# The softmax row scaling of a latent attention: a ScalarE copy with a scale in place of a VectorE multiplication

### What is the reference?

```python
scores = jnp.einsum('bhsr,bhlr->bhsl', q_r, k_r)      # 16 heads, 112 queries, 375 keys
attn = jax.nn.softmax(scores, axis=-1)
ctx_c = jnp.einsum('bhsl,bld->bhsd', attn, kv_r)
ctx_lat = jnp.einsum('bhsd,hkd->bhsk', ctx_c, w_kc_kv)
```

### What does the change do?

The multiplication leaves VectorE's queue; VectorE keeps the reciprocal. ScalarE's queue gets a copy with a scale per row, which waits for the reciprocal and stands behind the copy of the transposed tile of the batch element before, ahead of the slot's `after` parts, the high halves of the turned query and the query weight split.

```diff
+                    def normalise(b):
+                        act.wait_ge(rec_ready, ga * B + b + 1)
+                        act.activation(probs[:, b % 2, :], probs[:, b % 2, :], ACT.Copy, scale=prec[:, b:b + 1])\
+                           .then_inc(probs_ready, 1)
+
                     def keep_turned(g, b):
...
                         if g is not None:
                             keep_turned(g, behind)
+                        if a is not None:
+                            normalise(b)
                         for name in after:
                             use(name)
...
                         dve.wait_ge(exp_ready, G + 1)
                         dve.reciprocal(prec[:, b:b + 1], psum_e[:, b:b + 1]).then_inc(rec_ready, 1)
-                        dve.wait_ge(rec_ready, G + 1)
-                        dve.tensor_scalar(probs[:, b % 2, :], probs[:, b % 2, :], prec[:, b:b + 1], None, ALU.mult)\
-                           .then_inc(probs_ready, 1)
```

### Where does the old version spend its time?

The page is one execution under the profiler, slowest core; times in us unless marked ns, Lnnn a source line. Parts: engine busy times, 40 slices in busy tenths (PEclk is TensorE's granted clock), DMA queues, the critical chain, the costliest instruction groups (busy, mean ns, idle before and its releaser), DMA issues.

```text
span 2767.8 us, 40890 instructions
## 1 busy us (share of the span) xinstructions
PE 2461.5 (89%) x13984; PEld 2055.9 (74%) x13984; DVE 1506.8 (54%) x3071; ACT 1054.1 (38%) x2637; POOL 757.6 (27%) x689
## 2 busy tenths in 40 slices
PE   4799999998999969979899999978999999988886
PEld 2677777777877758858689889836777777777665
DVE  4777777776321132353455555655777777762112
ACT  2344444443211115534455555414444444431111
POOL 5443333332200022223211111004444444312002
PEclk7899999998999978979899999978999999989998
DMA  6422222011368830002111101001000000107775
GB/s 185 116 72 72 72 72 72 27 36 33 106 215 286 271 121 1 1 23 76 35 32 35 40 27 40 19 0 36 27 27 27 27 27 27 36 1 251 283 283 198
DMA packets 121212, 230.46 MB, mean 83 GB/s; under 512 B 11019, under 2 KB 62347, under 8 KB 120232
## 3 DMA queue, kind: packets, MB, share of 16 engines
q1 hardware_dynamic: 110084, 193.89, 21.6%
q0 software_dynamic: 11040, 35.40, 4.0%
HBM read 199.37 MB, written 47.19 MB: 89 GB/s over the span
## 4 chain that ended last, share of the span: by engine, by line
PE 59%; DVE 16%; issue 8%; DMA 7%; ACT 4%; POOL 3%; SPq 1%; DVEq 0%; ACTq 0%; POOLq 0%
PE bank L673 30%; PE bank L816 6%; PE bank L947 5%; DVE turned L1564 4%; DMA blk_gu<-in_L_gu 3%; PE bank L804 3%; PE bank L714 2%; PE bank L960 2%; DMA blk_gu<-gu_flat 2%; DVE nmax L1599 2%; DVE qb L1564 2%; DVE x L1542 2%; PE bank L688 1%; ACT sq L1176 1%; DVE ctx_lo L1619 1%
## 5 line engine op out<-in xcount | busy, mean ns | idle before, releaser
L1234 ACT ACTIVATE probs<-bank,nmax 112x375 f32<-112x375 f32 x384 | 220.3, 574 | 550.4 <-DVE nmax L1599 550.4
L816 PEld LDWEIGHTS bank<-probs_t,kv_r 125*128 125x128 f32 x2304 | 309.2, 192 | 59.2 <-issue 51.0
L1987 POOL TENSOR_TENSOR qb<-qb,turned 128x448 f32<-128x448 f32 x192 | 224.1, 1182 | 400.2 <-DVE turned L1564 400.2
L1599 DVE TENSOR_REDUCE nmax<-bank 112x1 f32<-112x375 f32 x384 | 208.3, 543 | 207.0 <-PE bank L673 203.8
L816 PE MATMUL bank<-probs_t,kv_r 125*128 125x112 f32 x2304 | 316.8, 274 | 0.5 <-DVE ctx_lo L1619 0.5
L947 PE MATMUL bank<-xt_blk,blk_gu 128*128 128x128 f32 (+1 forms) x1936 | 232.5, 280 | 51.9 <-DMA blk_gu<-in_L_gu 30.8
L947 PEld LDWEIGHTS bank<-xt_blk,blk_gu 128*128 128x128 f32 (+1 forms) x1936 | 223.2, 190 | 63.1 <-DMA blk_gu<-in_L_gu 37.1
L804 PEld LDWEIGHTS bank<-ident,probs 112*125 112x125 f32 x1152 | 172.9, 188 | 122.5 <-DVE probs L1607 79.8
L1542 DVE TENSOR_TENSOR x<-x,bank 128x448 f32<-128x448 f32 x416 | 249.0, 614 | 18.0 <-PE bank L673 15.1
L1607 DVE TENSOR_SCALAR probs<-probs,prec 112x375 f32<-112x375 f32 x384 | 234.4, 611 | 13.5
L804 PE MATMUL bank<-ident,probs 112*125 112x112 f32 x1152 | 195.9, 279 | 34.3 <-DVE probs L1607 32.2
(11 more groups left out here) (236 smaller groups left out, 5302.0 us busy)
## 6 DMA issues: line engine op xcount, KB each, us to landing
blk_gu<-in_L_gu SPq DMA_DIRECT2D x29, 1024.0 KB, 7.4
blk_gu<-gu_flat SPq DMA_DIRECT2D x21, 1408.0 KB, 8.1
w_vo<-in_L_vo SPq DMA_DIRECT2D x48, 320.0 KB, 2.9
blk_dn<-in_L_dn SPq DMA_DIRECT2D x29, 512.0 KB, 4.0
x_blk<-xg SPq DMA_DIRECT2D x50, 256.0 KB, 7.9
yg<-y_blk POOLq DMA_DIRECT2D x50, 256.0 KB, 5.1
w_q<-in_L_q SPq DMA_DIRECT2D x48, 256.0 KB, 3.2
gu_flat<-in_L_gu SPq DMA_DIRECT2D x22, 512.0 KB, 5.3
```

Source lines behind the costliest of these rows:

```text
L816: mm = pe.matmul(bank[7][:, (b % BH) * S:(b % BH + 1) * S], kv_r[:, b, c, :], probs_t[:, b % 2, c, :], start=(c == 0), stop=(c == KC - 1))
L1234: act.activation(probs[:, b % 2, :], bank[4 + b % 2][0:S, 0:L], ACT.Exp, bias=nmax[:, b:b + 1], scale=1.0, accum_out=psum_e[:, b:b + 1]).t ...
L1599: dve.tensor_reduce(nmax[:, b:b + 1], bank[4 + b % 2][0:S, 0:L], AX_X, ALU.max, negate=True)\
L1987: gp.tensor_tensor(qb[:, c, half(h)], qb[:, c, half(h)], turned[:, c, :], ALU.add)\
```

### How long did it take before?

| what | value |
|---|---|
| time, median of 3 runs (lowest, highest) | 2767.06 us (2761.93, 2769.48) |
| the profiled execution's own time, and its span | 2769.65 us, 2767.8 us |
| busy, share of the span: TensorE matmul, weight load | 89%, 74% |
| busy, share of the span: VectorE, ScalarE, GpSimd | 54%, 38%, 27% |
| the multiplication (L1607) x384: busy, mean, shortest, longest of one | 234.4 us, 611 ns, 414 ns, 1403 ns |
| the exponential (L1234) x384: busy, mean of one | 220.3 us, 574 ns |
| stretch 90 to 560 us (first latent attention): TensorE, VectorE, ScalarE busy | 439.02, 359.51, 220.02 us |
| stretch 1510 to 1700 us (second, without rope) | 187.66, 106.02, 98.22 us |
| stretch 1800 to 2440 us (third) | 580.89, 463.14, 276.78 us |

### Faster or slower?

The kernel now needs 0.83% less time.

| kernel | median (lowest to highest) | ratio to the kernel before, 95% interval |
|---|---|---|
| before | 2767.06 us (2760.75 to 2770.32) | |
| changed | 2744.35 us (2737.13 to 2747.33) | 0.9917 (0.9895 to 0.994) |

The changed kernel is 22.7 us faster, 0.8%. The spans of the two profiled executions, 2767.8 and 2735.3 us, differ by more, 32.5 us. The exponentials of ScalarE mark the stages, since each latent attention has 128 of them; the table has the time from the first to the last of each attention.

The account below looks back on a forecast made before the run. TensorE was taken to bound the latent attentions, stopped by VectorE's queue in rope heads; 45 us gained there less 18 us lost without rope gave 27 us, about 2740 us, 8 times in 10 between 2705 and 2772 us.

Parts of the forecast that it names:

- Four stops of TensorE a rope head, three for the probabilities, 3.9 us in all, and VectorE's queue sets them: In rope heads VectorE stops TensorE about four times, thrice for probabilities, once before the output projection, together 3.9 us a head.
- The sixth reciprocal comes 2.4 us sooner: In rope heads, with the multiplication out of its queue, VectorE reaches the sixth reciprocal about 2.4 us sooner.
- ScalarE's order brings the low context 1.0 us later against that reciprocal: In rope heads ScalarE waits for the sixth reciprocal before its copies, bringing the low context 1.0 us later against it.
- 1.4 us a rope head, 45 us in all: At the last stop of rope heads, 2.4 less 1.0 leaves 1.4 us a head, 45 us over 32 heads.
- A pass on ScalarE costs some 0.5 us: On ScalarE each scaling pass costs some 0.5 us; busy time in the first attention rises from 220 to about 275 us.
- 1.1 us a head without rope, 18 us: In heads without rope, scale 0.35 us later and context copy 0.75 us later lose 1.1 us a head, 18 us.
- 27 us gained: Whole kernel: 45 us won with rope less 18 us lost without, 27 us gained, about 2740 us.
- The way to the other side: ScalarE's waits delay context and query copies 2.6 us a rope head against 2.4 won; about 2790 us; slower, chance 0.16.

### Why was the prediction right in its sum, and which terms were off?

The kernel became 0.8% faster because VectorE no longer multiplies in the 32 heads with rope, where its full queue sets when TensorE stops. The time from one such head to the next fell from 34.90 to 33.13 us. With a pass of the multiplication's size put back on VectorE, while ScalarE still did the scaling, it rose to 35.12 us, and the whole took 2802.14 us for 2744.35. By an estimate from the rows, 1.68 of the 2.94 us that the passes took ahead of the sixth reciprocal were stretching beside GpSimd. Nearly half of what these heads gain is given back in the 16 heads without rope; with the scale on ScalarE in the rope heads alone the kernel took 2714.27 us.

Point by point:

- *Four stops of TensorE a rope head, three for the probabilities, 3.9 us in all, and VectorE's queue sets them.* Right: six whole heads of the kernel before have 15.1 and 8.2 us of these waits, 3.9 us a head. The gain is at the transposition, whose waits on the probabilities fell from 30.2 to 4.7 us in 450 us. The stop before the output projection stayed, 1.25 us a head for 1.37, only earlier in time.
- *The sixth reciprocal comes 2.4 us sooner.* Counted from the third, 12.46 us became 9.91, 2.55 us sooner. With a pass of the old size back in VectorE's queue it was 11.88 us, and the head longer by the same 2 us.
- *ScalarE's order brings the low context 1.0 us later against that reciprocal.* It was 0.75 us (3.08 became 3.83). With the first context copy moved ahead of the scale in ScalarE's order it was 3.30, and a head was 0.40 us shorter.
- *1.4 us a rope head, 45 us in all.* It was 1.77 us a head (34.90 to 33.13), close to 2.55 less 0.75; most of the miss is the second term. From first to last exponential the two rope attentions lost 50.8 us. That is less than 32 times 1.77, since the first and last heads of an attention have not all of the neighbouring work in them.
- *A pass on ScalarE costs some 0.5 us.* It is 0.608 us until its result is there, and the next copy starts 0.52 us behind its start (243.67 to 244.19), so 0.5 was right for the queue and low for the consumer. ScalarE's busy time from 90 to 560 us rose from 220 to 291 us, where 275 had been put. The page "ScalarE: Activation LUTs" of the Trainium skill (section "What ACT_TABLE_LOAD costs") gives for one activation 186 ns, 0.833 ns a column and about 93 ns for each operand that points to a value per partition. For 375 columns and the reciprocal that is an estimate of 591 ns, 17 ns under this trace.
- *1.1 us a head without rope, 18 us.* The mechanism was right and the size too small: 1.53 us a head, 24.1 us in the attention. Both parts that it named were there. For the later scale, behind the transposed copy, 0.35 us had been put, and the transposition's waits grew by 0.7 us a head. For the context copy behind the scale 0.75 us had been put: the low context came 0.89 us later against the sixth reciprocal, and the wait at the output projection grew by 0.7 us a head. Left out was the other context block: in the third slot its low half now holds up the values product for 0.26 us a head. With the first context copy ahead of the scale the wait at the output projection was gone and a head without rope took 26.90 us in place of 28.15, while the other two waits stayed.
- *27 us gained.* By the exponentials the three attentions lost 26.7 us, by the medians 22.7 us. The two errors, 6 us too little on either side, cancel, so the near hit of the sum is partly luck. The rest, 4 us, is no more than what a stretch of untouched code moved from run to run (741.2 to 751.3 us).

The way to the other side, in which ScalarE's order eats what VectorE wins, did not come about in the rope heads (0.75 us against 2.55) and did in the others, where VectorE's queue was not full: it had waited 1.00 us for ScalarE just ahead of the sixth reciprocal, and there was little to win.

### What carries over to other kernels?

A pass moved to an engine with spare time brings what the old engine's queue held up, less what stands behind the new pass in the new engine's order; read both off the same place of one period, as distances from one event. Ask it for each kind of loop body by itself: the same edit gave 1.77 us in one kind of head and cost 1.53 us in the other, and made for one kind alone it was worth 51 us in place of 23. When an engine takes over a wait, put what is ready and awaited elsewhere ahead of that wait: moving one copy so turned a gain of 23 us into one of 54.

### What did the runs show of the hardware?

- The scaling pass on VectorE, which reads SBUF alone, stretches while GpSimd works: 0.42 us became up to 1.40. As a multiplication of two tensors it does too: 0.55 us alone, 1.41 us when it started at 388.37, inside a GpSimd addition that ran from 388.22 to 389.37. It ended at 389.78, 0.41 us after the addition. A pass that started 0.04 us ahead of GpSimd took 0.55 us, and GpSimd's three additions took 3.71 us, where three additions of this size took 3.34 us in the changed kernel, without such a pass on VectorE (from 366.35). The turns of the query on VectorE, with one input in PSUM, took 0.61 us either way. By the page "SBUF — State Buffer" of the Trainium skill (section "SBUF: two separate sides"), VectorE in a two-port mode, or with two SBUF inputs against a GpSimd instruction that reads SBUF, shares one port pair with GpSimd: whichever starts first holds it for its whole instruction, and the other waits. The trace agrees, with these numbers; the expectation that this form would not stretch had been taken from passes with an input in PSUM.
- ScalarE's copy of the same tile, in and out of SBUF, took 0.597 to 0.617 us in all 384 cases of the changed kernel; in 135 of them GpSimd worked for over 0.3 us of it, and these took 0.597 to 0.613 us.
